# A fourth node comparison on ScalarE, and line places kept in PSUM, in the sorting stage of a graph kernel

### What does this kernel compute?

```python
ax  = segment_sum(edge_weight[:, None] * x[dst], src)      # layer 0
x   = layernorm(x + ax @ W + b)
u   = segment_sum(x[src], dst) + segment_sum(edge_attr, dst)   # layer 1
out = relu(u @ W1 + b1) @ W2 + b2 + x
x   = layernorm(x + layernorm(out) * gamma + beta)
```

### What does the change do?

The fourth comparison of each set (list 3) moves from VectorE to ScalarE, where two instructions make it: the square of (slot's node number minus the partition's number), and then the rectifier of one minus that square. TensorE waits for lists 0 to 2 on the old semaphore and for list 3 on a new one. The table of line places is copied once to a PSUM bank, and `steps` reads it there; the bank for it comes free because the start and line sums share the bank of the counts. On VectorE the `fill` addition and the `twin` pair are now ahead of `starts_of`, `targets_of` and `steps_to`; on TensorE `lines_of` is now ahead of `count`. `fill` also gets a wait of its own for `blocks`.

```diff
--- before.py
+++ after.py
@@ -568,6 +568,8 @@
         sixteenth = sb("a_sixteenth", [P, TILES])
         rel = sb("a_rel", [P, 2, SLOTS], BF16)
         weight = sb("a_weight", [P, 2, SLOTS])
+        minus_node = sb("a_minus_node", [P, 1])
+        apart = sb("a_apart", [P, RUN * P])
         at_hot = sb("a_at_hot", [P, LISTS, RUN * P])
         window = sb("a_window", [P, TURNS, P])
         rows = sb("a_rows", [P, TURNS, LISTS, LINE])
@@ -578,7 +580,8 @@
 
         ps_count = ps("a_ps_count", [P, 512])
         ps_rank = ps("a_ps_rank", [P, 512])
-        ps_start = ps("a_ps_start", [P, 512])
+        ps_start = ps_count[:, P:P + 2 + LISTS]
+        ps_place = ps("a_ps_place", [P, LISTS * P])
         ps_sent = ps("a_ps_sent", [P, 512])
         ps_at = [ps(f"a_ps_at{i}", [P, RUN * P]) for i in range(2)]
         ps_rows = [ps(f"a_ps_rows{i}", [P, RUN * P]) for i in range(2)]
@@ -623,6 +626,9 @@
         weight_ready = sem("a_weight_ready")
         at_spread = sem("a_at_spread")
         at_hot_ready = sem("a_at_hot_ready")
+        minus_ready = sem("a_minus_ready")
+        apart_ready = sem("a_apart_ready")
+        last_hot_ready = sem("a_last_hot_ready")
         rows_summed = sem("a_rows_summed")
         rows_ready = sem("a_rows_ready")
         pads_set = sem("a_pads_set")
@@ -813,7 +819,10 @@
                 if g == 0:
                     pe.wait_ge(rel_ready, m + 1)
 
-                pe.wait_ge(at_hot_ready, m * LISTS + (g + 1))
+                if g == 1:
+                    pe.wait_ge(last_hot_ready, m + 1)
+                else:
+                    pe.wait_ge(at_hot_ready, m * (LISTS - 1) + (1, 0, 2, 3)[g])
                 for r in range(RUN):
                     c = g * RUN + r
                     done = pe.matmul(ps_at[g % 2][:, r * P:(r + 1) * P], rel[:, u, c:c + 1].to_broadcast([P, P]), ident[:],
@@ -824,7 +833,10 @@
                 if g == 0:
                     pe.wait_ge(window_loaded[q], turn * 16 + 16)
 
-                pe.wait_ge(at_hot_ready, m * LISTS + (g + 3))
+                if g == LISTS - 1:
+                    pe.wait_ge(last_hot_ready, m + 2)
+                else:
+                    pe.wait_ge(at_hot_ready, m * (LISTS - 1) + (g + 2))
                 pe.wait_ge(rows_ready, m * SLOTS + RUN * (g + 1))
                 for r in range(RUN):
                     done = pe.matmul(ps_rows[g % 2][:, r * P:(r + 1) * P], at_hot[:, g, r * P:(r + 1) * P], window[:, q, :],
@@ -840,29 +852,28 @@
                 spread(n, q % 2, 2)
                 fetch(n, q, 1, turn)
                 spread(n, q % 2, 3)
+                if has(n + 2):
+                    lines_of(n + 2)
                 if has(n + 3):
                     count(n + 3, (q + 1) % 2)
                 fetch(n, q, 2, turn)
                 if has(n + 3):
                     ranks(n + 3)
-                if has(n + 2):
-                    lines_of(n + 2)
-                if has(n + 3):
                     starts_of(n + 3)
                 fetch(n, q, 3, turn)
-            pe.wait_ge(consts_ready, 4)
+            pe.wait_ge(consts_ready, 5)
             pe.wait_ge(made, 13)
             count(0, 0)
             ranks(0)
             starts_of(0)
+            lines_of(0)
             count(1, 1)
             ranks(1)
-            lines_of(0)
             starts_of(1)
             place(0, 0)
+            lines_of(1)
             count(2, 0)
             ranks(2)
-            lines_of(1)
             starts_of(2)
             each(pe, one)
 
@@ -872,6 +883,15 @@
         @block.scalar
         def _(act):
             act.sem_inc(rows_ready, 2 * RUN)
+            act.sem_inc(last_hot_ready, 1)
+
+            def heat(m):
+                g = LISTS - 1
+                act.wait_ge(at_spread, m * LISTS + (g + 1))
+                act.activation(apart[:], ps_at[g % 2][:], ACT.Square, bias=minus_node[:]).then_inc(apart_ready, 1)
+                act.wait_ge(apart_ready, m + 1)
+                act.wait_ge(rows_summed, m * LISTS + (g + 1))
+                act.activation(at_hot[:, g, :], apart[:], ACT.Relu, bias=kept.ones[:, 0:1], scale=-1.0).then_inc(last_hot_ready, 1)
             def widen_buckets(m):
                 if not isinstance(m, int) or m > 0:
                     act.wait_ge(hot_ready, m)
@@ -926,6 +946,7 @@
                     keep_places(n + 1, (q + 1) % TURNS, turn + (q + 1) // TURNS)
                 keep_rows(n, q, 0)
                 keep_rows(n, q, 1)
+                heat(n)
                 if has(n + 3):
                     keep_counts(n + 3)
                 if has(n + 2):
@@ -936,6 +957,9 @@
                 keep_rows(n, q, 3)
             widen_buckets(0)
             widen_buckets(1)
+            act.wait_ge(made, 12)
+            act.activation(minus_node[:], node_of[:], ACT.Copy, scale=-1.0).then_inc(minus_ready, 1)
+            act.wait_ge(minus_ready, 1)
             keep_counts(0)
             keep_ranks(0, 0)
             keep_counts(1)
@@ -953,7 +977,7 @@
 
         @block.vector
         def _(dve):
-            dve.sem_inc(at_hot_ready, 2)
+            dve.sem_inc(at_hot_ready, 1)
 
             def twins_of(m):
                 at = sorting.hi[:, bass.ds(m * TILES, TILES)]
@@ -975,10 +999,13 @@
                 dve.tensor_copy(starts[0:B + 1, bass.ds(m, 1), :].rearrange("p m k -> p (m k)"), ps_start[0:B + 1, 0:2])\
                     .then_inc(starts_ready, 1)
 
+            def fill_to(m):
+                dve.wait_ge(blocks_ready, m + 1)
+                dve.tensor_tensor(fill[0:B + 1, bass.ds(m + 1, 1)], fill[0:B + 1, bass.ds(m, 1)], blocks[0:B + 1, :], ALU.add).then_inc(fill_ready, 1)
+
             def steps_to(m):
-                dve.tensor_tensor(fill[0:B + 1, bass.ds(m + 1, 1)], fill[0:B + 1, bass.ds(m, 1)], blocks[0:B + 1, :], ALU.add).then_inc(fill_ready, 1)
                 dve.wait_ge(starts_ready, m + 1)
-                dve.tensor_scalar(steps[0:B + 1, :], place_of[0:B + 1, :],
+                dve.tensor_scalar(steps[0:B + 1, :], ps_place[0:B + 1, :],
                                   starts[0:B + 1, bass.ds(m, 1), 0:1].rearrange("p m k -> p (m k)"),
                                   starts[0:B + 1, bass.ds(m, 1), 1:2].rearrange("p m k -> p (m k)"),
                                   ALU.is_ge, ALU.mult).then_inc(steps_ready, 1)
@@ -1045,7 +1072,6 @@
                 heat(n, 2)
                 if has(n + 2):
                     parts_of(n + 2)
-                heat(n, 3)
                 if has(n + 1):
                     weights_of(n + 1, v)
                 if has(n + 2):
@@ -1057,12 +1083,13 @@
                 if has(n + 4):
                     buckets_of(n + 4, u)
                 if has(n + 3):
+                    fill_to(n + 3)
+                    twins_of(n + 3)
                     starts_of(n + 3)
                 if has(n + 2):
                     targets_of(n + 2, (q + 2) % TURNS, turn + (q + 2) // TURNS)
                 if has(n + 3):
                     steps_to(n + 3)
-                    twins_of(n + 3)
             dve.wait_ge(zeros_set, 5)
             buckets_of(0, 0)
             dve.wait_ge(made, 12)
@@ -1071,17 +1098,20 @@
             dve.tensor_scalar(before4[:], before_f[:], RUN * 0.0625, None, ALU.mult).then_inc(before4_made, 1)
             dve.tensor_tensor(steps_of[:], kept.ident[:], shift[:], ALU.add).then_inc(consts_ready, 1)
             dve.tensor_scalar(col_of[:], col_at[:], 0.0625, 0.46875, ALU.mult, ALU.subtract).then_inc(consts_ready, 1)
+            dve.tensor_copy(ps_place[:], place_of[:]).then_inc(consts_ready, 1)
+            dve.wait_ge(consts_ready, 5)
             twins_of(0)
             buckets_of(1, 1)
             blocks_of(0)
             starts_of(0)
+            fill_to(0)
             steps_to(0)
             blocks_of(1)
             starts_of(1)
             targets_of(0, 0, 0)
+            fill_to(1)
             steps_to(1)
             ranks_of(0)
-            dve.wait_ge(consts_ready, 4)
             parts_of(0)
             rows_of(0, 0)
             places_of(0, 0)
@@ -1090,6 +1120,7 @@
             blocks_of(2)
             starts_of(2)
             targets_of(1, 1, 0)
+            fill_to(2)
             steps_to(2)
             ranks_of(1)
             parts_of(1)
```

### What did one profiled run look like?

The page is one execution under the profiler, slowest core; times in us unless marked ns, Lnnn a source line. Parts: engine busy times, 40 slices in busy tenths (PEclk is TensorE's granted clock), DMA queues, the critical chain, the costliest instruction groups (busy, mean ns, idle before and its releaser), DMA issues. The chain is left out here.

```text
span 3536.0 us, 85019 instructions
## 1 busy us (share of the span) xinstructions
PE 3033.8 (86%) x27502; PEld 2921.3 (83%) x27502; DVE 2456.8 (69%) x4899; ACT 1396.5 (39%) x4298; POOL 2025.3 (57%) x1852
## 2 busy tenths in 40 slices
PE   3888888888888886899999688889999979999997
PEld 3788888878788876888888687878898879999996
DVE  5788888888888886677777333335555547878885
ACT  2566666666666665222222122223333312222221
POOL 2666666666666665222124577777777777676540
PEclk9788888898998899999999899999999989999998
DMA  9333333333333323888888466666666657676762
GB/s 351 146 151 148 147 149 151 148 151 145 151 148 145 116 103 118 270 282 280 274 276 261 146 206 196 210 192 217 209 215 212 209 170 237 224 236 230 238 228 84
DMA packets 334000, 686.77 MB, mean 194 GB/s; under 512 B 42260, under 2 KB 120980, under 8 KB 333910
## 3 DMA queue, kind: packets, MB, share of 16 engines
q1 hardware_dynamic: 206248, 420.58, 34.0%
q0 software_dynamic: 84352, 245.17, 21.0%
q10 hardware_dynamic: 43310, 19.90, 2.0%
HBM read 388.30 MB, written 297.18 MB: 194 GB/s over the span
## 5 line engine op out<-in xcount | busy, mean ns | idle before, releaser
L1537 POOL DMA_INDIRECT r_rows<-x_rows,r_index x896 | 848.0, 946 | 320.8 <-issue 273.3
L830 PE MATMUL a_ps_rows<-a_window,a_at_hot 128*128 128x128 f32 x3808 | 608.6, 310 | 190.3 <-DVE a_at_hot L1037 184.9
L830 PEld LDWEIGHTS a_ps_rows<-a_window,a_at_hot 128*128 128x128 f32 x3808 | 535.0, 217 | 212.0 <-issue 145.1
L757 POOL DMA_INDIRECT lines<-a_rows,a_target x476 | 505.8, 1063 | 341.6 <-ACT a_rows L917 263.6
L917 ACT ACTIVATE a_rows<-a_ps_rows,a_weight 128x128 f32<-128x128 f32 x1904 | 545.1, 371 | 307.0 <-PE a_ps_rows L830 302.6
L1199 PE MATMUL b_ps_ax<-b_hot,b_part 128*128 128x128 f32 x3920 | 463.8, 278 | 45.2 <-DVE b_hot L1264 44.4
L1199 PEld LDWEIGHTS b_ps_ax<-b_hot,b_part 128*128 128x128 f32 x3920 | 447.9, 193 | 57.4 <-DVE b_hot L1264 31.6
L1781 DVE TENSOR_SCALAR r_at_hot<-r_ps_at,r_node_of 128x512 f32<-128x512 f32 x295 | 221.4, 750 | 367.2 <-PE r_ps_at L1554 347.9
L1596 PE MATMUL r_ps_sum<-r_hot,r_attr 128*128 128x128 f32 x3332 | 422.4, 278 | 26.6 <-SPq L1318 13.4
L701 POOL TENSOR_TENSOR a_picked<-a_hot,a_own_rank 128x1372 f32<-128x1372 bf16 x119 | 322.6, 2711 | 189.4 <-DVE a_picked L965 184.7
L1596 PEld LDWEIGHTS r_ps_sum<-r_hot,r_attr 128*128 128x128 f32 x3332 | 397.4, 194 | 26.9 <-SPq L1318 13.6
(11 more groups left out here) (175 smaller groups left out, 4789.4 us busy)
## 6 DMA issues: line engine op xcount, KB each, us to landing
b_part<-lines SPq DMA_DIRECT2D x98, 1320.0 KB, 7.8
r_attr<-edge_attr_dram SPq DMA_DIRECT2D x118, 896.0 KB
x_lines<-r_stage SPq DMA_DIRECT2D x98, 768.0 KB
x_lines<-empty_line SPq DMA_DIRECT2D x98, 512.0 KB
lines<-empty_line SPq DMA_DIRECT2D x6, 4224.0 KB, 30.6
r_rows<-x_rows,r_index POOLq DMA_INDIRECT x896
a_window<-x_dram SPq DMA_DIRECT2D x119, 64.0 KB, 1.8
lines<-a_rows,a_target POOLq DMA_INDIRECT x476
```

Of the source, the lines that this page charges most:

```text
L757: pool.indirect_dma_start(lines, bass.IndirectOffsetOnAxis(target[:, q, g:g + 1], 0), rows[:, q, g, :], None)\
L830: done = pe.matmul(ps_rows[g % 2][:, r * P:(r + 1) * P], at_hot[:, g, r * P:(r + 1) * P], window[:, q, :], start=True, stop=True)
L1537: pool.indirect_dma_start(rows[:, q, t, :], None, x1_rows, bass.IndirectOffsetOnAxis(index[:, q, t:t + 1], 0)).then_inc(rows_gathered[q], 16)
```

### How long did it take before?

| what | value |
|---|---|
| time, median of 3 runs | 3539.09 us (3536.04 to 3545.64) |
| the profiled execution's own time | 3537.78 us |
| its span | 3536.0 us |
| sorting stage (first to last `heat`) | 71.1 to 1398.6 us, 119 sets |
| 600 to 900 us: TensorE busy | 252.63 us |
| 600 to 900 us: VectorE busy | 250.86 us |
| 600 to 900 us: ScalarE busy | 199.45 us |
| 600 to 900 us: GpSimd busy | 184.38 us |
| 600 to 900 us: granted TensorE clock, as a share of full | 0.88 |
| 600 to 900 us: mean share of the DMA engines | 0.39 |

### What was expected?

The prediction took the sorting stage's GpSimd-VectorE loop as the bound, with a TensorE chain taking back part: a period of about 10.35 us, 0.85 us times 117 sets, 100 us less, giving 3440 us, range 3395 to 3495.

### Did it help?

The kernel now needs 3.2% less time.

The changed kernel takes 3428.05 us (3426.27 to 3431.94, 4 runs), the kernel before 3541.84 us in the same runs (3536.04 to 3545.64): a ratio of 0.9682, 95% interval 0.9664 to 0.9699, about 114 us less. The profiled execution took 3431.94 us, its span is 3430.2 us.

The account below looks back on a forecast made before the run.

Parts of the forecast that it names:

- Pick loop to about 9.9 us: Sorting stage, GpSimd's pick and VectorE's work between picks: 11.24 us a set, to lose 1.3 to 1.4 us.
- Second loop at 10.0 us at full clock: Sorting-stage chain from comparison 0 through TensorE's fetches, line sums, counts, ranks to VectorE's blocks: 10.0 us, fetches 1.1 us.
- the counts wait behind the pair: Sorting stage: the counts come after ScalarE's added Square and Relu, about 0.6 us each; no price for waiting.
- Second loop at 10.6 us by the mean clock: Same chain from comparison 0 to VectorE's blocks, at 310 ns a pass and granted clock near 0.88: about 10.6 us.
- The likeliest period of 10.35 us: Expected time per sorting-stage set, saving 0.85 us in each of 117 sets, 100 us in all.
- Steps "0.7 us from PSUM I guess": VectorE's steps in the sorting stage: 0.7 us from PSUM, beside the pick, within 1.4 us of idle time.
- The way to the slower side: TensorE's low clock stays through its sorting-stage chain: fetches near 1.75 us, chain about 11.5 us, kernel 3570 us; chance 0.07.

### Why was the prediction right, and in two terms wrong?

**The main cause.** The sorting stage was paced by a loop of VectorE and GpSimd: the pick on GpSimd (2.7 us), and then VectorE's work from the reduction of a_picked to the next write of a_picked. The change takes 0.71 us of starts, target and steps and one comparison out of this loop, and the period falls from 11.24 to 10.21 us in the sets looked at, 0.96 us on average over 119 sets. That makes the stage 113 us shorter; 114 us were measured for the whole kernel. With the order changed, the table in PSUM and the comparison left on VectorE the kernel took 3462.2 us, 79 us less; with the comparison alone on ScalarE 3488.3 us, 52 us less. In the first of these the whole difference of a set, 11.24 to 10.53 us, is the 0.71 us that left the loop. So the larger half of a change that is named after ScalarE comes from the order on VectorE.

**Pick loop to about 9.9 us: right in kind, 0.3 us too short.** It was forecast to lose 1.3 to 1.4 us, and starts, target, steps and the comparison did take 0.71 and 0.67 us out of it. But two small waits came in, which the forecast did not have: `row`, which stood 0.35 us instead of 0.17 beside a GpSimd DMA instruction, and the pick, which stood 0.2 us longer behind GpSimd's DMA of list 2. So the loop stayed at 10.2 us, and it set the pace: from 300 to 1100 us VectorE waited for the pick in every set, and for TensorE in none. With one ScalarE operation, the widening of the values, moved out of the way of the rows of list 2, both waits went away and the kernel took 3415.1 us, 13 us less.

**Second loop at 10.0 us at full clock: right within 0.1 us, but it did not bind.** The forecast had TensorE and VectorE in a ring from the first comparison over fetches, line sums, counts, fetch 2 and ranks to the blocks and back, and let this ring take back what the pick loop had gained. In the changed kernel TensorE's sum for the blocks is ready some 0.09 us before VectorE could be held up by it, so the ring by itself is about 10.1 us long. With the pick's two waits removed, the kernel stopped there, at 10.12 us, with VectorE idle ahead of the blocks. What the forecast left out is that ScalarE's branch of the ring (rows, Square, Relu, counts) is as long as TensorE's: it let "the counts wait behind the pair" without a price, and it took Square and Relu at 0.6 us each where they are 0.71 and 0.72. With the widening moved, the two branches end within 0.02 us of each other.

**Second loop at 10.6 us by the mean clock: wrong.** The likeliest period of 10.35 us was put between 10.0 and 10.6, because the clock before was 0.88 on average and was assumed to stay. It went to 1.00, a pass of fetch from 310 to 283 ns, and the period came out at 10.20. The clock was no cause of the gain by itself: with the comparison on ScalarE alone it stayed at 0.84 to 0.87 and the kernel gained 52 us all the same, and with the order changed and the comparison on VectorE it was 1.00 and the gain was that of the loop, 0.71 us a set. But with the comparison alone, at the low clock, the kernel gained 52 us where 0.67 us in 119 sets would be 80, and in 15 of 74 sets VectorE waited for TensorE ahead of the blocks. What raised the clock isn't settled. The order alone doesn't: with the same order and the table in SBUF it was 0.78. The line sums now run ahead of the counts, and TensorE's wait ahead of fetch 2 is gone, but neither was tried alone.

**That 3440 us came so near 3428 is in part luck.** The clock made the second loop 0.25 us shorter than the middle that was forecast, and the two waits left the pick loop 0.3 us longer than its own forecast; the two misses went opposite ways. With the clock right and the waits still missing, the forecast would have been the 10.0 us of the second loop: 1.16 us times 119 sets below 3542 us, some 3404 us (an estimate).

**Steps "0.7 us from PSUM I guess", beside the pick in idle time: nearly right, and more important than it looked.** It took 0.81 us. The forecast treated the copy of the table to PSUM as a detail. With the same order and the table in SBUF the kernel takes 3945.8 us, 518 us more than the changed one, since `steps` then stands 3.07 us until the pick is over. The new order pays only with the table in PSUM.

**The way to the slower side** was a low clock in TensorE's chain. It did not come in the changed kernel. It can be seen in the kernel with the table in SBUF, where the clock was 0.78: the chain from the first comparison to the blocks took 7.71 us in one set and 10.29 us in the next, instead of 6.23. There it came together with the longer `steps`.

### What carries over to other kernels?

Look for the loop, not for the full engine: in the stage before no engine was over 85% busy, and the time followed the cycle that comes back to itself once a set. Every chain that comes back once a set has the length of the period, so measuring it does not show which one sets the pace; the engine that has no idle time ahead of a step, or how long a result lies ready before it is taken, does. The first thing to do with such a cycle is to move out of it, by order alone, what its next step does not need; here this brought more than giving work to another engine. What is moved then stands beside other work, so check which memory it reads: an operation that was cheap alone can be held up for its neighbour's whole length.

### What did the hardware show that was not expected?

- A `tensor_scalar` of 99x512 float32 on VectorE took 546 ns from SBUF alone, 3065 ns from SBUF beside a 2.7 us GpSimd multiply, and 810 ns from PSUM beside the same multiply. In a set of the kernel with the table in SBUF, the record of `steps` began 0.31 us ahead of the multiply's (613.27 and 613.58), while GpSimd's DMA instruction still ran (until 613.55), and yet it ended 0.29 us behind the multiply: the multiply went first.
- GpSimd's DMA instruction of 0.96 us held up `row`, a small `tensor_scalar` in SBUF, only near its end. In the changed kernel `row` begins some 0.6 us into it in 73 of 78 sets, takes 0.34 to 0.36 us and ends with it; with the comparison on VectorE, or with the widening moved, it begins 0.3 to 0.4 us into it in nearly all sets and takes 0.17 us.
- The Trainium skill, page "VectorE: DVE Perf Modes", section "Why PSUM operands drop a tier", says that an operand in PSUM keeps VectorE out of the mode that reads by two ports. The 810 against 546 ns agree in direction: the slower form is the one that is free of GpSimd.
- The granted clock is 0.84 to 0.91 in the kernels with the old order (windows from 300 to 1280 us), 0.99 to 1.00 in those with the new order and the table in PSUM, and 0.77 to 0.79 with the new order and the table in SBUF. It does not follow TensorE's busy time: of 300 us TensorE was busy 252.63 in the kernel before, 248.52 in the changed one, and 221.69 in the one with the table in SBUF.
